# Rows of idle identity products in seven waits of TensorE, eps in ScalarE's root, V's scales in steps of their own, and reordered engine programs

### Which function is being tuned?

```python
def _dequant(codes, scales):
    w = codes.astype(jnp.float32) - 8.0
    return w * jnp.repeat(scales, GS, axis=0)
...
q = _rope((hidden_states @ _dequant(q_codes, q_scales)) ...)   # (2, 32, 512, 128)
k = _rope((hidden_states @ _dequant(k_codes, k_scales)) ...)   # 8 heads, each used by 4 query heads
v = hidden_states @ _dequant(v_codes, v_scales)
scores = jnp.einsum('bhqd,bhkd->bhqk', q, k) * scale + mask[None, None]
attn = jax.nn.softmax(scores, axis=-1)
out = jnp.einsum('bhqk,bhkd->bhqd', attn, v)
return out @ _dequant(o_codes, o_scales)
...
x = x + _L0_attn_ref(_layernorm(x, axis=-1), ...)
x = x + _L0_ffn_ref(_layernorm(x, axis=-1), ...)
```

### What was edited?

PE's program gets rows of idle identity products in seven places, `idle.x8` being eight products behind the wait "x": each multiplies 256 columns of the identity, read as bf16, into a bank whose contents are not read before it is written anew. One row stands behind the first K products, one behind the V products of group 0, four places (five steps) among groups 0 to 2, and one ahead of the first FFN unit, 50 products in all. The root of the first norm takes eps as ACT's bias, so the DVE steps that added eps and negated the mean are gone. The scales of V, six operations in a row before, are five steps that stand apart, with the scales of O behind them. All five programs are rearranged as well, from the loads to the FFN; of these only the beginnings are shown.

```diff
@@ -62,7 +62,6 @@

 EXACT = NH - HPG
 LATE, LATE_BANKS = 6, 3
-POOL_TILES = (2,)
...
 SP_STEPS = """
-load_x.0 load_x.1 load_x.2 load_x.3 load_scales load.KV@0 load.Q@0 load.Q@1 load.KV@1 load_rope load_mask
...
-load.O@5 load_gate.0 load_gate.3 load_up.3 load.O@6 load.O@7 load_wide load_down store"""
+load_x.0 load_x.1 load_x.2 load_x.3 load_scales load.KV@0 load.Q@0 load.KV@1 load.Q@1 load_rope load_mask load.Q@2
...
 POOL_STEPS = """
-norm_x.2 convert.Q@0 set_mask convert.Q@1 convert.KV@1 sine@0 convert.KV@2 add_pairs@1 convert.Q@2 normed.0@0
...
-normed.3@6 normed.0@7 normed.1@7 normed.2@7 normed.3@7 widen set_mean"""
+norm_x.2 set_mask convert.Q@0 convert.KV@1 convert.Q@1 sine@0 convert.KV@2 add_pairs@1 convert.Q@2 normed.0@0
...
 ACT_STEPS = """
-root.0 root.1 xt_hi.0 root.2 root.3 xt_hi.1 convert.KV@0 xt_hi.2 xt_hi.3 table.Exp scaled.K0@0 scaled.Q0@0
-scaled.Q2@0 scaled.V0@0 swap@0 scaled.K0@1 scaled.Q0@1 copy_v@0 scaled.Q2@1 scaled.V0@1 exp.0@0 exp.1@0 swap@1
...
+root.0 root.1 xt_hi.0 root.2 root.3 xt_hi.1 convert.KV@0 xt_hi.2 xt_hi.3 scaled.K0@0 scaled.Q0@0 scaled.Q2@0
+scaled.V0@0 table.Exp scaled.K0@1 swap@0 scaled.Q0@1 scaled.Q2@1 copy_v@0 scaled.V0@1 exp.0@0 exp.1@0 swap@1
+scaled.K0@2 exp.2@0 convert.O@0 scaled.Q0@2 copy_pt.0@0 exp.3@0 copy_pt.1@0 scaled.Q2@2 exp.0@1 exp.1@1
...
 DVE_STEPS = """
-look.0 moment.0 variance.0 look.1 inverse.0 moment.1 norm_x.0 variance.1 look.2 inverse.1 moment.2 norm_x.1 look.3
-moment.3 variance.2 inverse.2 variance.3 xt_lo.0 inverse.3 norm_x.3 scale.V scale.K xt_lo.1 xt_lo.2 scale.Q
-xt_lo.3 paired.K1@0 paired.K2@0 paired.K3@0 paired.Q1@0 paired.Q3@0 add_pairs@0 paired.V1@0 paired.V2@0 cosine@0
...
+look.0 moment.0 inverse.0 look.1 norm_x.0 moment.1 look.2 inverse.1 norm_x.1 moment.2 look.3 inverse.2 scale.V0
+moment.3 scale.K inverse.3 xt_lo.0 scale.V1 norm_x.3 scale.V2 xt_lo.1 xt_lo.2 xt_lo.3 scale.O scale.Q scale.V3
+paired.K1@0 paired.K2@0 scale.V4 paired.K3@0 paired.Q1@0 paired.Q3@0 paired.V1@0 paired.V2@0 add_pairs@0
+paired.V3@0 paired.K1@1 cosine@0 paired.K2@1 paired.K3@1 paired.Q1@1 rope_sum@0 paired.Q3@1 masked.0@0 masked.1@0
...
 PE_STEPS = """
-turn_x.0 turn_x.1 turn_x.2 turn_x.3 begin.0 begin.1 begin.2 begin.3 project.Q0@0 project.Q1@0 project.Q2@0
-project.Q3@0 project.V0@0 project.V1@0 project.V2@0 project.V3@0 project.K0@1 project.K1@1 project.K2@1
-project.K3@1 project.Q0@1 turn_v@0 project.Q1@1 project.Q2@1 project.Q3@1 project.V0@1 scores.0@0 scores.1@0
-project.V1@1 project.V2@1 project.V3@1 scores.2@0 project.K0@2 turn.0@0 project.K1@2 project.K2@2 scores.3@0
...
+turn_x.0 turn_x.1 turn_x.2 turn_x.3 begin.0 begin.1 begin.2 begin.3 idle.x8 project.Q0@0 project.Q1@0 project.Q2@0
+project.Q3@0 project.V0@0 project.V1@0 project.V2@0 project.V3@0 idle.v6 project.K0@1 project.K1@1 project.K2@1
+project.K3@1 project.Q0@1 turn_v@0 project.Q1@1 idle.t10 idle.t6 project.Q2@1 idle.o4 project.Q3@1 project.V0@1
+scores.0@0 scores.1@0 project.V1@1 project.V2@1 scores.2@0 project.V3@1 project.K0@2 scores.3@0 project.K1@2
+project.K2@2 idle.t4 turn.0@0 project.K3@2 idle.o6 project.Q0@2 project.Q1@2 turn.1@0 project.Q2@2 scores.0@1
+turn.2@0 scores.1@1 project.Q3@2 scores.2@1 project.V0@2 turn.3@0 turn_v@1 project.V1@2 project.V2@2 values.1@0
...
+out.1@6 values.0@7 out.2@6 values.1@7 out.3@6 out.0@7 out.1@7 out.2@7 out.3@7 y.mean y.turn idle.y6 unit.0 unit.1
+unit.2 turn_h.0 unit.3 unit.4 turn_h.1 unit.5 unit.6 turn_h.2 unit.7 unit.8 unit.9 turn_h.3 unit.10 unit.11"""

...
-        neg_mean = sb("neg_mean", [P, TT])
+        eps = sb("eps", [P, 1])
         rope = sb("rope_sb", [HD, 2, 2, S])
         mask = sb("mask_sb", [P, S])
         scales = sb("scales_sb", [P, KB * NH + 2 * KB * NKV + NB * NH + KB])
...
@@ -564,6 +562,7 @@
         @block.gpsimd
         def _(pool):
             nc.gpsimd.memset(ident[:], 0.0).then_inc(zeroed, 1)
+            nc.gpsimd.memset(eps[:], EPS).then_inc(eps_set, 1)
             pool.wait_ge(zeroed, 1)
             nc.gpsimd.affine_select(out=ident[:], in_=ident[:], compare_op=ALU.not_equal, fill=1.0, base=0,
                                     pattern=[[-1, P]], channel_multiplier=1).then_inc(ident_set, 1)
...
@@ -589,8 +588,7 @@
                 if name == "norm_x":
                     t = int(at)
                     pool.wait_ge(x_rstd, t + 1)
-                    pool.wait_ge(x_neg_mean, POOL_TILES.index(t) + 1)
-                    nc.gpsimd.tensor_scalar(xn[:, t], x_in_sb[:, t], neg_mean[:, t:t + 1], rstd[:, t:t + 1], ALU.add,
+                    nc.gpsimd.tensor_scalar(xn[:, t], x_in_sb[:, t], moments[:, t, 0:1], rstd[:, t:t + 1], ALU.subtract,
                                             ALU.mult).then_inc(xn_set[t], 1)

             steps(POOL_STEPS, emit)
@@ -663,8 +661,10 @@
                 shared(act, nc.scalar, name, at, g)
                 if name == "root":
                     t = int(at)
-                    act.wait_ge(x_var, t + 1)
-                    nc.scalar.activation(root[:, t:t + 1], rstd[:, t:t + 1], ACT.Sqrt).then_inc(x_rooted, 1)
+                    act.wait_ge(x_moments, t + 1)
+                    act.wait_ge(eps_set, 1)
+                    nc.scalar.activation(root[:, t:t + 1], moments[:, t, 1:2], ACT.Sqrt,
+                                         bias=eps[:, 0:1]).then_inc(x_rooted, 1)
                 if name == "xt_hi":
                     t = int(at)
                     act.wait_ge(xn_turned, t + 1)
@@ -793,12 +793,6 @@
                 if name == "moment":
                     dve.wait_ge(x_stat, t + 1)
                     nc.vector.bn_aggr(moments[:, t], stats[:, t]).then_inc(x_moments, 1)
-                if name == "variance":
-                    dve.wait_ge(x_moments, t + 1)
-                    nc.vector.tensor_scalar(rstd[:, t:t + 1], moments[:, t, 1:2], EPS, None, ALU.add).then_inc(x_var, 1)
-                    if t in POOL_TILES:
-                        nc.vector.tensor_scalar(neg_mean[:, t:t + 1], moments[:, t, 0:1], -1.0, None,
-                                                ALU.mult).then_inc(x_neg_mean, 1)
                 if name == "inverse":
                     dve.wait_ge(x_rooted, t + 1)
                     nc.vector.reciprocal(rstd[:, t:t + 1], root[:, t:t + 1]).then_inc(x_rstd, 1)
@@ -813,25 +807,31 @@
                                                    in1=xt_hi[:, :, t * P:(t + 1) * P], op0=ALU.mult,
                                                    op1=ALU.subtract).then_inc(xt_lo_set, 1)

-            def scale_v():
-
-
-                nc.vector.tensor_scalar(v_power[:], v_sc.bitcast(I32), EXPONENT, None,
-                                        ALU.bitwise_and).then_inc(v_step, 1)
+            def scale_v(step):
+
+
                 power = v_power[:].bitcast(F32)
-                dve.wait_ge(v_step, 1)
-                nc.vector.tensor_tensor(power[:, 0:2], power[:, 0:2], power[:, 2:4], ALU.max).then_inc(v_step, 1)
-                dve.wait_ge(v_step, 2)
-                nc.vector.scalar_tensor_tensor(out=v_top[:], in0=power[:, 0], scalar=TINY, in1=power[:, 1], op0=ALU.max,
-                                               op1=ALU.max).then_inc(v_step, 1)
+                after(dve, v_step, step)
+                if step == 0:
+                    dve.wait_ge(scales_in, 16)
+                    nc.vector.tensor_scalar(v_power[:], v_sc.bitcast(I32), EXPONENT, None,
+                                            ALU.bitwise_and).then_inc(v_step, 1)
+                if step == 1:
+                    nc.vector.tensor_tensor(power[:, 0:2], power[:, 0:2], power[:, 2:4], ALU.max).then_inc(v_step, 1)
+                if step == 2:
+                    nc.vector.scalar_tensor_tensor(out=v_top[:], in0=power[:, 0], scalar=TINY, in1=power[:, 1],
+                                                   op0=ALU.max, op1=ALU.max).then_inc(v_step, 1)
+                if step == 3:
+                    nc.vector.reciprocal(v_under[:], v_top[:]).then_inc(v_step, 1)
+                if step == 4:
+                    nc.vector.scalar_tensor_tensor(out=v_sc, in0=v_sc, scalar=V_UP / X_UP,
+                                                   in1=v_under[:].unsqueeze(1).broadcast_to([P, KB, NKV]), op0=ALU.mult,
+                                                   op1=ALU.mult).then_inc(v_sc_set, 1)
+
+            def scale_o():
                 dve.wait_ge(v_step, 3)
-                nc.vector.reciprocal(v_under[:], v_top[:]).then_inc(v_step, 1)
                 nc.vector.tensor_scalar(o_up[:], v_top[:], 1.0 / V_UP, None, ALU.mult).then_inc(o_sc_set, 1)
                 nc.vector.tensor_scalar(o_down[:], v_top[:], -8.0 / V_UP, None, ALU.mult).then_inc(o_sc_set, 1)
-                dve.wait_ge(v_step, 4)
-                nc.vector.scalar_tensor_tensor(out=v_sc, in0=v_sc, scalar=V_UP / X_UP,
-                                               in1=v_under[:].unsqueeze(1).broadcast_to([P, KB, NKV]), op0=ALU.mult,
-                                               op1=ALU.mult).then_inc(v_sc_set, 1)

```

(117 more changed lines are left out.)

49 lines of the change are left out of this document (19 added, 30 removed).

### What did one profiled run look like?

How to read it: one execution, slowest core, us unless ns; L and a number is a source line. 1 busy time by engine, 2 the same in 40 slices (tenths; PEclk the granted TensorE clock), 3 DMA queues, 4 the chain that set the end, 5 groups by cost and what they waited for, 6 DMA issues and landing times.

```text
span 181.5 us, 3450 instructions; the slowest of 8 cores (175.8 to 181.5 us)
## 1 busy us (share of the span) xinstructions
PE 155.9 (86%) x1090; PEld 112.8 (62%) x1090; DVE 150.5 (83%) x403; ACT 135.0 (74%) x260; POOL 101.9 (56%) x84
## 2 busy tenths in 40 slices
PE   0479748949998999999988999996979899999893
PEld 0378335318656767558756765664669878877771
DVE  1894998995759999988989799989999697797961
ACT  3277583908897998798897799999998548967620
POOL 1018373836899999999999998599346000000000
PEclk9999985985999999999999999999999999999999
DMA  6999999930799999999607906066029700000001
GB/s 149 264 312 331 309 346 309 347 119 0 252 293 311 343 338 336 340 337 358 287 2 300 391 6 231 4 204 222 38 101 397 310 10 0 0 0 2 4 0 58
DMA packets 6210, 36.11 MB, mean 199 GB/s; under 512 B 688, under 2 KB 944, under 8 KB 2992
## 3 DMA queue, kind: packets, MB, share of 16 engines
q1 hardware_dynamic: 6192, 35.89, 57.9%
HBM read 35.62 MB, written 0.26 MB: 198 GB/s over the span
## 4 chain that ended last, share of the span: by engine, by line
PE 45%; ACT 14%; POOL 12%; issue 10%; DVE 10%; DMA 6%; SPq 1%; ACTq 0%; POOLq 0%; DVEq 0%
PE bank L937 7%; PE bank L941 6%; DMA codes_in<-qkv_codes 6%; PE bank L1051 5%; PE bank L1053 5%; PE bank L1052 5%; PE bank L951 4%; DVE acc L734 4%; POOL swapped L441 4%; PE bank L992 4%; ACT o_codes_sb L410 3%; PE bank L970 3%; POOL roped L446 3%; POOL codes L420 2%; PE bank L1010 2%
## 5 line engine op out<-in xcount | busy, mean ns | idle before, releaser
L770 DVE SCALAR_TENSOR_TENSOR yt<-bank,scales_sb,yt 128x128 f32<-128x128 f32 x112 | 31.1, 342 | 1.6 <-PE bank L1010 1.5
L941 PE MATMUL bank<-xt_hi,codes 128*128 128x512 f16 x60 | 23.7, 395 | 3.9 <-DVE acc L734 2.2
L420 POOL TENSOR_SCALAR codes<-codes_in 128x2048 f16<-128x2048 int32 (+1 forms) x15 | 23.4, 1557 | 5.3 <-DMA codes_in<-qkv_codes 4.2
L734 DVE SCALAR_TENSOR_TENSOR acc<-bank,scales_sb,acc 128x512 f32<-128x512 f32 x32 | 23.8, 745 | 1.4 <-PE bank L941 0.2
L616 ACT ACTIVATE part<-bank,scales_sb 128x128 f32<-128x128 f32 x64 | 18.1, 369 | 9.3 <-PE bank L937 8.9
L951 PE MATMUL bank<-roped 128*128 128x128 f32 (+3 forms) x64 | 23.9, 470 | 1.0 <-POOL roped L446 0.8
L471 POOL TENSOR_SCALAR probs<-probs,recips 128x128 f32<-128x128 f32 (+3 forms) x32 | 16.9, 531 | 12.7 <-DVE recips L751 9.8
L941 PE MATMUL bank<-xt_lo,codes 128*128 128x512 f16 x60 | 23.4, 390 | 0.0
L441 POOL TENSOR_TENSOR swapped<-swapped,rope_sb 128x1024 f32<-128x1024 f32 x8 | 19.0, 2377 | 4.8 <-ACT swapped L628 4.7
L937 PE MATMUL bank<-xt_hi,codes 128*128 128x128 f16 x128 | 19.3, 236 | 2.7 <-DVE pair L719 1.8
L937 PE MATMUL bank<-xt_lo,codes 128*128 128x128 f16 x128 | 19.4, 236 | 0.0
(11 more groups left out here) (114 smaller groups left out, 393.4 us busy)
## 6 DMA issues: line engine op xcount, KB each, us to landing
codes_in<-qkv_codes SPq DMA_DIRECT2D x8, 1024.0 KB, 10.0
codes_in<-o_codes SPq DMA_DIRECT2D x8, 1024.0 KB, 9.4
codes_in<-qkv_codes SPq DMA_DIRECT2D x8, 512.0 KB, 7.0
codes_in<-down_w SPq DMA_DIRECT2D x1, 3584.0 KB, 14.3
up<-up_w SPq DMA_DIRECT2D x3, 1024.0 KB, 11.1
gate<-gate_w SPq DMA_DIRECT2D x3, 1024.0 KB, 11.9
up<-x SPq DMA_DIRECT2D x4, 256.0 KB, 3.9
rope_sb<-rope SPq DMA_DIRECT2D x1, 1024.0 KB, 16.2
```

The costliest lines, as they stand in the source:

```text
L420: last = ops.tensor_scalar(dst, src, -8.0, 1.0, ALU.add, ALU.mult)
L734: last = nc.vector.scalar_tensor_tensor(out=dst, in0=src[:], scalar=by, in1=so_far, op0=ALU.mult, op1=ALU.add)
L770: nc.vector.scalar_tensor_tensor(out=yt[:, nb], in0=out_bank(nn)[:, nb * OWN:(nb + 1) * OWN], scalar=o_sc[:, nb, nn:nn + 1], in1=yt[:, nb] ...
L941: last = nc.tensor.matmul(dst[:], wk[:, kb], xx[:, kb], start=xx is xt_hi, stop=xx is xt_lo)
```

### How fast was the old version?

| | before |
|---|---|
| time, median of 3 runs | 182.17 us (181.47 to 182.39) |
| the profiled execution, its own time | 183.27 us |
| its span, slowest core | 181.5 us |
| spans of cores 0 to 7 | 176.8, 175.9, 180.0, 180.2, 177.6, 176.5, 181.5, 175.8 us |
| their mean granted clock | 0.997, 1.000, 0.978, 0.968, 0.999, 1.000, 0.962, 1.000 |
| PE busy | 155.9 us (86%) |
| DVE busy | 150.5 us (83%) |
| ACT busy | 135.0 us (74%) |
| POOL busy | 101.9 us (56%) |

### What was expected?

The prediction took the kernel as bound by its slowest core, with slow cores losing time between 24 and 48 us. It summed 182.2 - 3.9 + 0.8 - 0.3 = 178.8 us, between 176.8 and 182.0.

### Did it help?

The kernel now needs 2.2% more time.

| | before | changed |
|---|---|---|
| time, median | 182.28 us (181.47 to 192.95, 4 executions) | 185.97 us (185.49 to 186.06, 4 executions) |
| ratio to before, 95% interval | | 1.0217 (1.0153 to 1.0282) |
| span, slowest core of the profiled execution | 181.5 us | 184.2 us |
| spans of the eight cores | 175.8 to 181.5 us | 183.2 to 184.2 us |

In these executions the changed kernel was slower by 2.2%, with an interval from 1.5 to 2.8%. The comparison leaves out executions in which one die (four of the cores) alone was slowed, but in the profiled execution of the changed kernel all eight cores ran at a lowered clock from about 137 us on, so this clock is in the 2.2%.

The account below looks back on a forecast made before the run.

Parts of the forecast that it names:

- Step 1: Seven PE waits, mostly in the opening: 50 idle products keep the clock up, slowest core ends at 177.6 instead of 181.5, -3.9 us.
- The fear that the unfilled wait of 2.34 us would still drop the clock: PE's gap before the turn of V, given no row: it still drops the clock on one core; time 183.3 us.
- Step 2: PE's program: rows longer than their waits delay PE, +0.8 us in all, not the full 1.6, as DVE is busier.
- Step 3: Opening: shorter norm and divided V steps remove small DVE operations, but the arrival of codes bounds it, -0.3 us.
- Step 4: Rearranged programs further on, behind the opening: set to 0.
- The forecast's way to a slower kernel: Opening: unfilled gap drops one core's clock, rows run at 0.22 us each ahead of late work; 183.3 us, slower 0.12.

### Why was the prediction wrong?

**The main cause.** The changed kernel became slower than the kernel before because TensorE's granted clock fell to 0.81 at about 137 us and stayed there nearly to the end. From the mean of y to the end a core takes 38.0 to 38.4 us at clock 1.00, in every kernel profiled, and 41.9 to 42.1 us at 0.81; with the last output projection ahead of it (4.4 to 4.5 instead of 3.81 us) that is about 4.5 us. In one execution of the changed kernel two cores fell and ended at 183.8 and 183.1 us, while the six others stayed at 1.00 and ended at 178.9 to 180.2. Of 18 executions of the changed kernel 10 took 184.7 to 186.1 us with this fall, two took 195.5 and 196.8, and the six without it took 181.6 to 183.5, the same as the kernel before. The forecast had no term for the clock at the end, because no core of the profiled kernel before had been at 0.81. It was also wrong without the fall: it said 178.8 us, and the unfallen executions had a median of 182.0.

**What brings the fall.** It came in 12 of 18 executions of the changed kernel and in none of 31 of the kernel before whose clocks were recorded. (Of four more without recorded clocks one took 192.95 us, some 10 us above the others, so it is not shown that the kernel before never falls.) Two comparisons on one chip carry weight: with POOL's old operation the changed kernel fell in 5 of 6 executions, while the changed kernel without the idle rows fell in 0 of 4, and the kernel before with the rows alone in 0 of 4. So the rows have a part in it, and so has something in the rest of the change. Which part is open. The changed order behind 100 us, added to the kernel before with the rows, gave 0 of 4, but on a chip on which the changed kernel was not run. The order of the loads is not needed: with it put back, and POOL's operation too, 2 of 6 fell beside 8 of 14 of the changed kernel, and 1 of 6 of the kernel before with the rows and the changed loads; these counts are too small to rank.
**Step 1 of the forecast: the rows of idle products keep the clock up, -3.9 us. Right in mechanism, somewhat large in size.** In the profiled execution before, three cores fell to clock 0.50 at about 25.5 us for 6.8 us, two of them again at 39 us, and ended at 180 to 182 us; the others ended at 176 to 178. With the rows alone added to the kernel before, 31 of 32 cores had a mean clock of 0.997 or more (one had 0.989), and the kernel took 180.14 us against 183.06, so 2.9 us, the rows' own price included. Part of the excess is in the arithmetic: the 3.9 us were read from an execution that took 183.27 us and were taken off 182.2. From 183.3 the same terms give 179.9 us. The fear that the unfilled wait of 2.34 us would still drop the clock did not come true. With idle products ahead of it PE arrived later: that wait was 1.3 to 1.5 us on the eight cores with the rows alone, and under 0.2 us in the changed kernel.

**Step 2: the delays by the rows, +0.8 us. Near in size:** with the rows alone the undisturbed cores ended 0.5 us later (177.1 against 176.6 us).

**Step 3: the shorter norm and the divided V steps, -0.3 us. Wrong in sign: about +1.5 us.** I counted the small DVE operations that go away and did not price what replaced them on POOL. With the mean subtracted, POOL's 128x512 operation takes 2.07 to 2.30 us, where with the negated mean added it took 0.76 on all eight cores. PE waits for it. With only the old form put back into the changed kernel, it took 0.76 to 0.79 us, PE began the tile 1.20 us earlier, and the undisturbed cores ended at a median of 177.6 us instead of 179.1, on another chip; two undisturbed cores read beside each other were 1.36 us apart at 28 us and 1.3 us apart at the mean of y. With the order of the loads put back as well this gain did not show (179.3 against 179.1 us). The operand stands in another column too (the pair of moments in place of a tile of its own), and that was not tried apart from the operation.

**Step 4: the rearranged programs, 0. This is the step that failed.** The forecast put the rest of the change at nothing without a reason. The fall to clock 0.81, which cost about 4 us, came in the changed kernel (5 of 6 executions with POOL's old operation) and not with the rows alone (0 of 4 on the same chip), so the rest of the change (the order of programs and loads, the norm and the V steps) has a part in it, beside the rows. At full clock too it was not free: the changed order behind 100 us, added to the kernel before with the rows, went with undisturbed cores at 178.4 us instead of 177.1, on two chips (1.8 us rather than 1.3 if each is set against the kernel before on its own chip, with 176.2 and 176.6 us), and the whole changed kernel without the slow POOL operation had 177.6. So the order costs between 0.5 and 1.8 us.

**The sum.** From 182.7 us, the median of the kernel before beside the 14 executions: -2.9 by the rows, +1.5 by POOL, +0.5 or more by the order of the programs give 181.8 us, and the unfallen executions had a median of 182.0: no difference to before (ratio 0.998, 0.994 to 1.002). The gain of the rows was real and was spent on POOL's operation and on the order; the fall at the end, some 4 us more, then made the kernel slower. The forecast's way to a slower kernel, idle rows running at half speed in the opening, was not it.

### What carries over to other kernels?

Where cores lose time at half clock behind waits of PE, short rows of idle products in the waits can pay: here 50 products won 2.9 us of 183, with 0.5 us of price counted in. Take them alone first; one rewrite of a small operation on POOL ate half of the gain, and only a run with that operation put back shows it. Look at the mean clock of every core over many executions: the clock of 0.81 at the end was in none of the recorded executions of the kernel before, and it turned a kernel as fast as the old one into one 1.3% slower at the median of 14. And when an effect comes in some executions only, run the unaltered kernel on the same chip beside each variant; four executions without it are weak evidence.

### What did the runs show of the hardware?

- A third value of the granted clock, 0.81 (0.8125 in the records), from about 137 us nearly to the end, on one to four pairs of cores. The tail of 38.2 us then takes 42.1 us, a factor of 1.10, and the 32 products of the output projection 4.5 instead of 3.81 us. The products of 512 float32 columns follow each other after 0.263 us instead of 0.226, a factor of 1.16 and not 1/0.8125 = 1.23; what else spaced them at full clock is not shown.
- On POOL, subtracting a column of the moments and scaling took 2.07 to 2.30 us for 128x512 float32, adding a negated column of its own and scaling 0.76 to 0.79 us.
- Waits of PE of 4.0 to 6.6 us that ended at 57 to 60 us went with the half clock on all eight cores (the kernel before with the rows and the changed loads). In the changed kernel with POOL's operation and loads as before, waits of 1.78 to 2.76 us that ended at 40.5 to 42 us went with it on five cores, and waits of 1.31 to 2.09 us passed without it on the other three.
